# A decoder layer with sparse experts: routing steps of the second token group stand at another place in the expert loop

**Profile.** One profiled execution on the slowest core, in us unless ns is written; L12 is line 12 of the kernel. 1 busy time (PEld: TensorE's weight loads), 2 busy tenths in 40 slices (PEclk: granted clock), 3 DMA queues, 4 the chain that ended last, 5 costly groups with the idle time before them and its releaser, 6 DMA issues. The chain is left out here.

```text
span 1074.0 us, 22976 instructions
## 1 busy us (share of the span) xinstructions
PE 893.6 (83%) x6694; PEld 682.8 (64%) x6694; DVE 732.8 (68%) x2148; ACT 685.6 (64%) x2423; POOL 567.7 (53%) x862
## 2 busy tenths in 40 slices
PE   5899999999999999999999869999874772699840
PEld 3677777777777777777767657767653651577630
DVE  3577777787777787777878886777763460355654
ACT  3778877887777887887788847777751330355310
POOL 5655444555544565544456537777740337453362
PEclk8999999999999999999999989999986886799965
DMA  4980000000000000000000000000004001312223
GB/s 133 220 94 9 9 10 7 7 12 7 7 7 10 7 12 8 7 7 10 9 9 9 8 6 24 29 26 22 19 21 119 23 26 53 111 38 68 64 79 110
DMA packets 63300, 39.17 MB, mean 36 GB/s; under 512 B 15905, under 2 KB 60193, under 8 KB 63233
## 3 DMA queue, kind: packets, MB, share of 16 engines
q1 hardware_dynamic: 58688, 28.89, 12.1%
q0 software_dynamic: 4544, 9.45, 2.6%
HBM read 21.51 MB, written 16.81 MB: 36 GB/s over the span
## 5 line engine op out<-in xcount | busy, mean ns | idle before, releaser
L464 ACT ACTIVATE prob<-ps,negmax 128x128 f32<-128x128 f32 x512 | 179.7, 381 | 26.2 <-DVE negmax L583 26.2
L384 POOL TENSOR_TENSOR prob<-prob,recip 128x512 f32<-128x512 f32 x128 | 133.1, 1041 | 48.4 <-DVE recip L588 45.3
L472 ACT ACTIVATE xprob<-ps,xmax 128x128 f32<-128x128 f32 x512 | 144.5, 413 | 19.7 <-DVE xmax L583 19.1
L393 POOL TENSOR_TENSOR qk_sin<-qk,sin_sb 128x128 f32<-128x128 f32 x256 | 114.5, 468 | 65.0 <-ACT qk L451 64.5
L1477 POOL DMA_INDIRECT answered<-ysb,goes_to x78 | 76.0, 975 | 95.6 <-DVE ysb L1559 70.3
L583 DVE TENSOR_REDUCE negmax<-ps 128x4 f32<-128x512 f32 x128 | 85.0, 686 | 44.9 <-PE ps L813 44.9
L464 ACT ACTIVATION_READ_ACCUMULATOR prob<-ps,negmax 128x1 f32 x512 | 113.2, 221 | 0.0
L583 DVE TENSOR_REDUCE xmax<-ps 128x4 f32<-128x512 f32 x128 | 87.1, 688 | 32.9 <-PE ps L872 32.9
L399 POOL TENSOR_TENSOR qk<-qk_cos,qk_sin 128x256 f32<-128x256 f32 x128 | 94.5, 739 | 21.2 <-DVE qk_cos L592 21.2
L408 POOL TENSOR_TENSOR ve<-mv,eps 128x1 f32<-128x1 f32 x64 | 12.1, 189 | 175.6 <-DVE mv L606 175.6
L451 ACT ACTIVATE qk<-ps 128x512 f32<-128x512 f32 x128 | 75.5, 627 | 45.1 <-PE ps L789 45.1
(11 more groups left out here) (204 smaller groups left out, 2288.4 us busy)
## 6 DMA issues: line engine op xcount, KB each, us to landing
xg<-placed SPq DMA_DIRECT2D x8, 528.0 KB, 6.5
yq<-answered SPq DMA_DIRECT2D x8, 512.0 KB
placed<-blank_x SPq DMA_DIRECT2D x1, 3008.0 KB, 26.3
xf<-in_x SPq DMA_DIRECT2D x32, 64.0 KB, 1.9
xres<-in_x SPq DMA_DIRECT2D x32, 64.0 KB
cx<-in_ctx SPq DMA_DIRECT2D x32, 64.0 KB, 1.8
out_y<-yo SPq DMA_DIRECT2D x8, 256.0 KB, 2.3
placed<-blank_x SPq DMA_DIRECT2D x1, 1984.0 KB, 24.3
```

The lines of the kernel that those rows point to most:

```text
L384: nc.gpsimd.tensor_tensor(prob[:, n], prob[:, n], recip[:, n, :, None].broadcast_to([128, 4, S]), ALU.mult).then_inc(normed, 1)
L393: last = nc.gpsimd.tensor_tensor(sines[:, :, side, :], part[:, :, 1 - side, :], table, ALU.mult)
L464: last = nc.scalar.activation(prob[:, n, j, :], bank(name)[:, j * S:(j + 1) * S], ACT.Exp, bias=negmax[:, n, j:j + 1], accum_out=sums[:, n ...
L472: last = nc.scalar.activation(xprob[:, n, g, :], bank(name)[:, g * S:(g + 1) * S], ACT.Exp, bias=xmax[:, n, g:g + 1])
```

**Starting point.**

| what | before |
| --- | --- |
| median of three runs (lowest to highest) | 1074.73 us (1073.93 to 1077.39) |
| the profiled execution's own time, and its span | 1075.83 us, 1074.0 us |
| busy: TensorE, its weight loads | 893.6 us (83%), 682.8 us (64%) |
| busy: VectorE, ScalarE, GpSimd | 732.8 us (68%), 685.6 us (64%), 567.7 us (53%) |
| mean granted TensorE clock | 0.935 of full speed |
| the expert phase's first load to the end | 816.2 to 1074.0 us |

**Task.**

```python
x = _layernorm(x + self_attention(x))              # 16 heads of 64
x = _layernorm(x + cross_attention(x, ctx))        # 16 heads of 8
# the expert layer
scores = (einsum('btd,ed->bte', x, router_w) + router_b) / max(temperature, 0.1)
for _ in range(3):                                 # Sinkhorn
    scores = scores - logsumexp(scores, axis=-1)   # over the experts
    scores = scores - logsumexp(scores, axis=-2)   # over the tokens of a sequence
gates = exp(scores); gates = gates / (gates.sum(-1) + 1e-8)
vals, idx = top_k(gates, 2)
w = vals / (vals.sum(-1) + 1e-8)
g = relu(einsum('btd,edf->btef', x, wg)); p = einsum('btd,edf->btef', x, wp)
all_out = einsum('btef,efd->bted', g * p, wo)
x = _layernorm(2 * x + sum(w * all_out[idx]))      # x + (x + expert_out)
```

**Modification.** The second group's stages are spread otherwise over the blocks. Stages 0 to 30: an even stage stays with block k / 2, an odd one goes to the block after. Stages 31 to 39 get a block each: `GATES` 16, `TOP0` 17, `TOP1` 18, `WEIGHT` 19, `COUNT` 20, `ENDS` 22, `PLACE` 23, `SLOT` 24, `TABLE` 25. ScalarE now runs a block's stages behind `split_x`, ahead of `relu`; TensorE runs them behind `expert_up`, ahead of `hidden_back`; VectorE still runs them at the end of the block. GpSimd's scatter of the second group stands ahead of the send of block 24, where it stood ahead of that of block 18.

```diff
         ROUTED = {}
-        for k in range(STAGES):
-            ROUTED.setdefault(k // 2, []).append((1, k))
-        DISPATCHED = 18
+        for k in range(SINK * SINKHORN_ITERS + 1):
+            ROUTED.setdefault((k + 1) // 2, []).append((1, k))
+        for k in range(SINK * SINKHORN_ITERS + 1, STAGES):
+            ROUTED.setdefault(k - SINK * SINKHORN_ITERS // 2 + (1 if k > COUNT else 0), []).append((1, k))
+        DISPATCHED = 24
...
             for i in range(NB + 1):
                 if i + 1 < NB:
                     split_x(i + 1)
+                for g, k in ROUTED.get(i, ()):
+                    routing.act(act, g, k)
                 if i < NB:
                     relu(i)
                 if i >= 1:
                     hidden_back(i - 1)
-                for g, k in ROUTED.get(i, ()):
-                    routing.act(act, g, k)
...
                     expert_up(i, owners[i])
+                for g, k in ROUTED.get(i, ()):
+                    routing.pe(pe, g, k)
                 if 1 <= i <= NB:
                     hidden_back(i - 1)
                 if i >= 2:
                     expert_down(i - 2, owners.pop(i - 2))
-                for g, k in ROUTED.get(i, ()):
-                    routing.pe(pe, g, k)
```

**After the run.** New time over old: 0.985, so faster.

The changed kernel took 1058.81 us (median of eight runs, 1056.47 to 1062.62) against 1075.19 us for the kernel before in the same series (1073.92 to 1079.83): a ratio of 0.985, with a 95% interval of 0.983 to 0.987, or 16.4 us less. The profiled execution took 1055.83 us, less than any of the eight timed runs; its span is 1054.0 us.

The account below looks back on a forecast made before the run. The prediction took the kernel, where the change acts, as bound by waits between engines. Gains of 10, 3 and 3 us less about 2 us gave 14 us off TensorE's path: 1061 us, range 1049 to 1072 us.

Parts of the forecast that it names:

- the main cause: Beside the routing, TensorE waits in order for VectorE: idle 1.28 us for `laT`, 4.10 us for `COUNT`.
- The transposes: Six transposing stages on TensorE, behind the next block's `expert_up`: gain about 1.7 us of their 2.3 us excess, 10 us.
- `COUNT`'s move: TensorE's `COUNT`, idle 4.10 us before, goes behind the next block's `expert_up`: gain 3 us.
- ScalarE's ten stages: Ten routing stages on ScalarE: gain only from `split_x` going ahead, 0.3 us each, 3 us.
- Spreading the last nine stages: VectorE's long last stages burden six more blocks, which ran plain: a cost of about 2 us.
- The scatter's stall: Three blocks in 36.0 us while GpSimd issues its DMAs: moves by some blocks, keeps its length.
- The forecast's way to the other side: Stall depends on where engines stand when the scatter starts, grows by half, 18 us, to about 1079 us; slower: chance 0.08.

**Why the prediction was right, and where its terms were not.**

The forecast was 1061 us, 14 us faster, in a range from 1049 to 1072 us; 1058.8 us was measured. The direction, the place and the main cause were right. That the sum came within 3 us is partly luck: three of its four terms were off by 2.6 to 6 us, and their errors cancelled.

**The main cause.** The second group's routing chain passes six times from VectorE to a TensorE transpose. Before, that transpose stood at the end of a block on TensorE and waited there for VectorE's last work in the same block, and the next block's transpose and up projection stood behind it in TensorE's program. With TensorE's seven routing stages moved behind the next block's up projection, and nothing else changed, the kernel took 1063.6 us, 12.8 us less than before. With the six transposes moved alone it took 1064.0 us, so they are nearly all of this. In the traces of the kernel before and of the one with all seven stages moved, blocks 0 to 16 fell from 45.0 to 32.0 us and TensorE's idle time in them from 10.2 to 3.1 us.

**The transposes were priced at 10 us, 1.7 us each; measured 11.4 us, about 2 us each.** The mechanism was right, and the size too within the interval of the runs (9.9 to 16.3 us). The idle time in front of the six transposes was only 5.9 us in the trace of before (0.61 to 1.48 us each). Two more parts stand behind each of them. TensorE was idle again, for 0.33 to 0.44 us, ahead of the next block's input transpose, 2.5 us in all six. And after some of these waits it ran at the lower clock: in the block behind the first `laT` the way from the input transpose to the hidden values took 1.90 us (836.45 to 838.35), where the changed kernel took 1.18 us (829.90 to 831.08). The forecast's price came from the interval between two blocks' hidden values, 4.10 against 1.83 us, which holds all three parts; the idle time in front of the transpose holds one.

**`COUNT`'s move was priced at 3 us; it measured 0.4 us, inside the spread of the runs.** This step failed. TensorE waited 4.10 us ahead of `COUNT`, the routing's counting matmuls, and the prediction took the wait for the cost of where `COUNT` stands. But VectorE was the limit in that block: it ran two top-k stages, 3.3 us of work, before the next block's `x_lo` (the low part of the split input, which TensorE's next steps need). With `COUNT` moved and the top-k stages left together, TensorE waited 2.60 us for `x_lo` at the same place, and the six blocks there took 19.8 us with the move and without it. The wait went when the top-k stages were spread: with that alone `COUNT` stood where it had stood and waited for nothing.

**ScalarE's ten stages were priced at 3 us; they gave nothing that can be measured.** With ScalarE's order changed alone the kernel took 1076.6 us against 1076.4 us, and on top of TensorE's move it added nothing (1063.8 against 1063.6 us). Alone it left TensorE's waits nearly as they were (1.12 us for the first `laT`, the routing's scores that VectorE makes, against 1.28 us). Beside the other move, the traces show TensorE's idle time in blocks 0 to 16 fall from 3.1 to 1.6 us, but its busy time rise from 28.8 to 30.5 us, and the stretch stay at 32.0 us. The busy time is not ScalarE's doing as far as the traces show: in both the clock was low when block 0 began, and it rose 2.5 us later with TensorE's move alone and 6 us later with both. So a gain of about 1.6 us may be hidden.

**Spreading the last nine stages was priced at 2 us of cost; it gave 4.2 us (2.4 to 8.1 us).** This is the largest error, 6 us, and its sign was wrong. The prediction saw that long VectorE stages would fall on six more blocks, and saw neither that these blocks have room for them nor that two such stages in one block were what `COUNT` waited for. In a plain block VectorE is busy about 1.0 us of 1.83 us (25.5 of 45.0 us in a plain stretch), so a stage of its own runs partly in time that was idle. With the stages spread alone the kernel took 1072.2 against 1076.4 us. The block interval at the two top-k stages, 7.67 us before, became two of 2.5 us. The twelve blocks that carry this routing and the same expert work took 26.7 us, where they had taken 32.4 us, at a granted clock of 1.00 instead of 0.83; 2.1 us of this came back as loss in the eight blocks behind the scatter, which now had the start at the lower clock.

**The scatter's stall was expected to keep its length, and did.** Three blocks took 36.3 us in it before and 35.6 us after, and from 35.9 to 36.9 us in the six kernels with a part of the change or with fillers, whether the scatter stood ahead of send 18 or 24. The forecast's way to the other side, a stall longer by half, didn't come.

**What the clock gave** wasn't a term of its own, and how much of the gain it is stays open. These rows show two stretches of the kernel before behind waits for `laT` and the same times in the changed kernel (the clock is the third number from the end):

```profile
838.00:840.00 2.00, 2.00 (x10) 1.85 (x9) 0.79 (x3) 0.77 (x2) 0.00 (x0) 0.53 0.01 2
852.00:854.00 2.00, 2.00 (x10) 1.70 (x9) 0.42 (x1) 0.77 (x2) 0.00 (x0) 0.50 0.11 37
```

```profile
838.00:840.00 2.00, 1.81 (x10) 1.23 (x9) 1.10 (x6) 1.29 (x6) 0.58 (x1) 1.00 0.09 33
852.00:854.00 2.00, 2.00 (x13) 1.64 (x12) 1.14 (x6) 1.00 (x4) 0.97 (x1) 1.00 0.09 33
```

Of the 12.9 us of blocks 0 to 16, 4.3 us are shorter busy time for the same 158 instructions. In every trace the clock is at its lower level, 1.2 GHz, when block 0 begins; in both of these it first rises 6.4 us later. What differs is what follows: before block 16 it fell again for about 3.5 and 7.2 us in the kernel before, and never in the changed one. The other traces agree: in the three more kernels whose transposes stand at the end of the block it fell again, for 3.5 to 10 us in all, and in the three more with the transposes moved it didn't. But the amount varies: with only the last stages spread, TensorE's and ScalarE's instructions in blocks 0 to 15 are those of before, and in its trace these blocks took 41.8 us at a clock of 0.94, where the kernel before took 45.0 us at 0.81. And with the waits kept but filled with idle transposes the clock of blocks 3 to 22 rose from 0.85 to 0.94 while the timed runs stayed at 1076.2 against 1075.4 us; these fillers covered only a part of the waits.

**What to carry to other kernels.**

Here an engine that waited in place for a side chain paid more than the wait in front of the instruction, 11.4 against 5.9 us: put the side chain's instruction behind the next work that is ready, and price the wait by the interval between blocks, not by the idle time in front of the instruction. Before a wait is counted as a gain, look at what the engine waited for: if the producer itself is the limit of that block, the wait moves to the next thing that it makes. Long stages of a side chain were cheaper one a block than two, as each block left that engine idle time to put them in.

**What the hardware showed that was not expected.**

**The scatter's stall had the same size wherever it stood.** While GpSimd issues 24 indirect DMAs, one each 1.28 us, and three or four sends right behind them, the other engines make three blocks in 35.6 to 36.9 us, in eight traces, though the scatter starts at 870 us in one and at 890 us in another. Rows of the timeline of the kernel after, inside it:

```profile
901.61 0.35 DVE L1563 TENSOR_SCALAR ysb<-ps,weight 128x128 f32<-128x128 f32 x1 [10.38 <-remote]
902.08 0.97 POOL L1346 DMA_INDIRECT placed<-x_all,place  x1 [0.30 <-issue]
902.20 1.22 PE L1638 MATMUL ps<-fwo_sb,hT 128*128 x4 [6.41 <-issue]
902.30 0.28 ACT L1507 ACTIVATE x_hi<-ps 128x128 fp32r<-128x128 f32 x1 [7.32 <-remote]
```

All three engines are idle for 6 to 10 us and released by nothing that the profile can name ("remote", "issue"). The DMA engines are not full there: 51 GB/s from 900 to 904 us, at a share of 0.15. Only in the last 7 us of the stall, from 908 us on, when SyncE's loads of the second group's blocks run, is the share 0.98 and more. What holds the engines was not tried. The Trainium skill says on its page "Runtime: NRT & Kernel Launch", section "Instruction fetch mechanics", that each engine's sequencer fetches its program through a DMA queue of its own, and that the cost of going from one block of it to the next is mostly hidden. No run here shows whether it is hidden in this stretch; the trace counts no packet on the instruction queues from 880 to 908 us, and six from 840 to 880 us.

**The same instructions ran at different clocks in different executions.** TensorE's work in blocks 0 to 15 is the same in the kernel before and in the one with the last stages spread alone, and its 158 instructions were busy 34.86 us at a granted clock of 0.81 in one trace and 31.28 us at 0.94 in the other. The Trainium skill's page "TensorE: Matmul & The Clock Gate", section "Part 1: The HAM clock gate", says that the moment at which the clock changes varies from run to run; these traces agree: the first rise came 6.4 us behind block 0's hidden values in one and 1.4 us in the other, and 3.6 us of busy time lie between them. Spans of two profiles are a poor measure of a few microseconds for another reason too: block 0's hidden values came between 820.6 and 828.2 us in eight traces of one and the same attention phase.
